# The gather-and-project stage of a two-layer transformer kernel: two token groups interleaved on VectorE, the key normalisation one group later, three PSUM pairs, and GpSimd's powers moved behind the 11th and 15th of 16 gathers

### What does this kernel compute?

```python
# the two groups of experts, top 2 of 32 each, brought back to the tokens and added to x
out = (out0 * TOP_K + out1 * TOP_K) / (TOP_K + TOP_K)
...
x = x + _gdn(_layernorm(x, ln1_g, ln1_b), Wq, Wk, Wv, Wb, Wg, Wo, bo)   # second layer
...
q = (x @ Wq).reshape(B, S, H, Dh) * Dh ** (-0.5)
k = (x @ Wk).reshape(B, S, H, Dh)
k = k / (jnp.linalg.norm(k, axis=-1, keepdims=True) + 1e-06)
v = (x @ Wv).reshape(B, S, H, Dh)
beta = jax.nn.sigmoid(x @ Wb)
g = jax.nn.sigmoid(x @ Wg)
```

### Which lines change?

The stage has the same arithmetic and the same 16 gathers in a group. On VectorE the order within a pass is now: sums and first moments of group t, the sum of squared keys of group t-2, bias of tiles 0 and 1 of group t-1, centring and second moments of group t, bias of tiles 2 and 3 of group t-1, key scaling of group t-2, last centring of group t. The projection has three PSUM pairs. GpSimd raises to the power after gathers 11 and 15 of the next group, and the squares move from GpSimd to ScalarE. VectorE, TensorE and ScalarE run this stage as straight code instead of a loop of two groups.

```diff
@@ -1411,7 +1411,7 @@
         length = ph.sb("length", [P, GT * H])
         inv_len = ph.sb("inv_len", [P, GT * H])
         ps_t = [ph.ps(f"ps_t{k}", [P, GP]) for k in range(KD)]
-        ps_p = [ph.ps(f"ps_p{i}", [P, 1024]) for i in range(2)]
+        ps_p = [ph.ps(f"ps_p{i}", [P, 1024]) for i in range(3)]
 
         gate = ph.sem("gate")
         consts_in = ph.sem("consts_in")
@@ -1461,42 +1461,37 @@
 
         @block.gpsimd
         def _(pool):
-            for s in (root_z, root_h, squared):
+            for s in (root_z, root_h):
                 s.prime(pool)
             pool.memset(neg_half[:, :], -0.5).then_inc(set_up, 1)
             pool.wait_ge(set_up, 1)
 
-            def fetch(t, tiles):
+            def fetch(t, first, last):
                 p = t % 2
                 pool.wait_ge(added.sem, added.before(t))
-                for i in tiles:
-                    for y in range(NY):
-                        g, k = divmod(y, TOPK)
-                        pool.indirect_dma_start(
-                            out=y_in[:, p, i, y, :], out_offset=None, in_=slots_y,
-                            in_offset=bass.IndirectOffsetOnAxis(ap=pos[:, t * GT + i, g, k:k + 1], axis=0)
-                        ).then_inc(y_landed.sems[p], 32)
-
-            def square(t):
-                k = pr[:, t % 2, :, D:2 * D]
-                pool.wait_ge(proj_kept.sem, proj_kept.at(t))
-                pool.wait_ge(k_done.sem, k_done.before(t, 1))
-                pool.tensor_tensor(sq[:, :, :], k, k, ALU.mult).then_inc(squared.sem, 1)
-
-
-            fetch(0, range(GT))
-            for t in range(N + 1):
-                if t + 1 < N:
-                    fetch(t + 1, range(GT // 2))
-                if t < N:
-                    pool.wait_ge(norm_z.sem, norm_z.at(t, 2 * GT + 1))
-                    pool.tensor_tensor(rstd[:, 0, :], veps[:, 0, :], neg_half[:, :], ALU.pow).then_inc(root_z.sem, 1)
-                    pool.wait_ge(norm_h.sem, norm_h.at(t, 2 * GT + 1))
-                    pool.tensor_tensor(rstd[:, 1, :], veps[:, 1, :], neg_half[:, :], ALU.pow).then_inc(root_h.sem, 1)
-                if t + 1 < N:
-                    fetch(t + 1, range(GT // 2, GT))
-                if t:
-                    square(t - 1)
+                for iy in range(first, last):
+                    i, y = divmod(iy, NY)
+                    g, k = divmod(y, TOPK)
+                    pool.indirect_dma_start(
+                        out=y_in[:, p, i, y, :], out_offset=None, in_=slots_y,
+                        in_offset=bass.IndirectOffsetOnAxis(ap=pos[:, t * GT + i, g, k:k + 1], axis=0)
+                    ).then_inc(y_landed.sems[p], 32)
+
+            def root(t, of, which, steps):
+                pool.wait_ge(of.sem, of.at(t, 2 * GT + 1))
+                pool.tensor_tensor(rstd[:, which, :], veps[:, which, :], neg_half[:, :], ALU.pow).then_inc(steps.sem, 1)
+
+            fetch(0, 0, GT * NY)
+            for t in range(N):
+                more = t + 1 < N
+                if more:
+                    fetch(t + 1, 0, 11)
+                root(t, norm_z, 0, root_z)
+                if more:
+                    fetch(t + 1, 11, 15)
+                root(t, norm_h, 1, root_h)
+                if more:
+                    fetch(t + 1, 15, GT * NY)
 
         @block.vector
         def _(v):
@@ -1523,23 +1518,36 @@
                     for i in range(GT):
                         if y:
                             v.wait_ge(added.sem, added.at(t, (y - 1) * GT + i + 1))
-                        before = x2[:, p, i, :] if y else flat(x1_sb[:, bass.ds(t * GT + i, 1), :])
+                        before = x2[:, p, i, :] if y else x1_sb[:, t * GT + i, :]
                         v.scalar_tensor_tensor(x2[:, p, i, :], y_in[:, p, i, y, :], w_c[:, p, i * NY + y:i * NY + y + 1],
                                                before, ALU.mult, ALU.add).then_inc(added.sem, 1)
-                v.wait_ge(added.sem, added.at(t))
-                layer_norm(v, t, norm_z, root_z, x2[:, p], z[:, p], stats[:, 0], mv[:, 0], veps[:, 0, :], rstd[:, 0, :], gate)
-                v.wait_ge(norm_z.sem, norm_z.at(t))
-                v.wait_ge(turned.sem, turned.before(t))
-                layer_norm(v, t, norm_h, root_h, z[:, p], hn[:, p], stats[:, 1], mv[:, 1], veps[:, 1, :], rstd[:, 1, :], gate)
-
-            def finish(t, p):
-                v.wait_ge(stored.sems[p], stored.before(t, p))
+
+            def moments(t, steps, src, which):
                 for i in range(GT):
+                    v.bn_stats(stats[:, which, i, :], src[:, i, :]).then_inc(steps.sem, 1)
+                for i in range(GT):
+                    v.wait_ge(steps.sem, steps.at(t, i + 1))
+                    hold(v, gate)
+                    v.bn_aggr(mv[:, which, i, :], stats[:, which, i, :]).then_inc(steps.sem, 1)
+                v.wait_ge(steps.sem, steps.at(t, 2 * GT))
+                v.tensor_scalar(veps[:, which, :], mv[:, which, :, 1], EPS, None, ALU.add).then_inc(steps.sem, 1)
+
+            def centre(t, steps, roots, src, dst, which):
+                v.wait_ge(roots.sem, roots.at(t))
+                for i in range(GT):
+                    v.tensor_scalar(dst[:, i, :], src[:, i, :], mv[:, which, i, 0:1], rstd[:, which, i:i + 1],
+                                    ALU.subtract, ALU.mult).then_inc(steps.sem, 1)
+
+            def add_bias(t, p, tiles):
+                for i in tiles:
                     v.wait_ge(projected.sem, projected.at(t, i + 1))
-                    v.tensor_tensor(pr[:, p, i, :], ps_p[i % 2][:, 0:PW], bias[:, :], ALU.add).then_inc(proj_kept.sem, 1)
+                    v.tensor_tensor(pr[:, p, i, :], ps_p[(t + i) % 3][:, 0:PW], bias[:, :], ALU.add).then_inc(proj_kept.sem, 1)
+
+            def lengths(t):
                 v.wait_ge(squared.sem, squared.at(t))
                 v.tensor_reduce(norm2[:, :], sq[:, :, :].rearrange("q n (h d) -> q (n h) d", h=H), X, ALU.add).then_inc(k_done.sem, 1)
 
+            def scale_keys(t, p):
                 v.wait_ge(root_k.sem, root_k.at(t))
                 v.tensor_scalar(root0[:, :], length[:, :], 1e-18, None, ALU.max).then_inc(k_done.sem, 1)
                 v.wait_ge(k_done.sem, k_done.at(t, 2))
@@ -1556,7 +1564,29 @@
                 k = pr[:, p, :, D:2 * D].rearrange("q n (h d) -> q n h d", h=H)
                 v.tensor_tensor(k, k, inv_len[:, :].rearrange("q (n h) -> q n h", n=GT).unsqueeze(3).to_broadcast([P, GT, H, HD]),
                                 ALU.mult).then_inc(k_done.sem, 1)
-            staged(v, N, combine, finish)
+
+            for t in range(N + 2):
+                p, late, pl = t % 2, t - 1, (t - 1) % 2
+                if t < N:
+                    combine(t, p)
+                    v.wait_ge(added.sem, added.at(t))
+                    moments(t, norm_z, x2[:, p], 0)
+                if t >= 2:
+                    lengths(t - 2)
+                if 1 <= t <= N:
+                    v.wait_ge(stored.sems[pl], stored.before(late, pl))
+                    add_bias(late, pl, (0, 1))
+                if t < N:
+                    centre(t, norm_z, root_z, x2[:, p], z[:, p], 0)
+                    v.wait_ge(norm_z.sem, norm_z.at(t))
+                    moments(t, norm_h, z[:, p], 1)
+                if 1 <= t <= N:
+                    add_bias(late, pl, (2, 3))
+                if t >= 2:
+                    scale_keys(t - 2, p)
+                if t < N:
+                    v.wait_ge(turned.sem, turned.before(t))
+                    centre(t, norm_h, root_h, z[:, p], hn[:, p], 1)
 
         @block.tensor
         def _(pe):
@@ -1578,42 +1608,61 @@
                     mm.then_inc(turned.sem, 1)
                 pe.wait_ge(h_ready.sem, h_ready.at(t))
                 for i in range(GT):
-                    pe.wait_ge(proj_kept.sem, proj_kept.at(t, i - 1))
+                    pe.wait_ge(proj_kept.sem, proj_kept.at(t, i - 2))
                     for a, b in HALVES:
                         for k in range(KD):
-                            mm = pe.matmul(ps_p[i % 2][:, a:b], h_t[:, k, i * P:(i + 1) * P], w_s[:, k, a:b],
+                            mm = pe.matmul(ps_p[(t + i) % 3][:, a:b], h_t[:, k, i * P:(i + 1) * P], w_s[:, k, a:b],
                                            start=(k == 0), stop=(k == KD - 1))
                     mm.then_inc(projected.sem, 1)
-            staged(pe, N, turn_and_project)
+            for t in range(N):
+                turn_and_project(t, t % 2)
 
         @block.scalar
         def _(act):
-            for s in (weights_at, kept, h_ready, root_k, sigmoid):
+            for s in (weights_at, kept, h_ready, root_k, sigmoid, squared):
                 s.prime(act)
 
-            def fetch(t, p):
+            def fetch(t):
                 act.wait_ge(added.sem, added.before(t))
                 hold(act, gate)
```

(42 more changed lines are left out.)

### What does the profiler show before the change?

How to read it: one execution, slowest core, us unless ns; L and a number is a source line. 1 busy time by engine, 2 the same in 40 slices (tenths; PEclk the granted TensorE clock), 3 DMA queues, 4 the chain that set the end, 5 groups by cost and what they waited for, 6 DMA issues and landing times. The chain is left out here.

```text
span 4666.7 us, 120429 instructions
## 1 busy us (share of the span) xinstructions
PE 3661.3 (78%) x41173; PEld 1987.8 (43%) x41175; DVE 2600.0 (56%) x5435; ACT 2042.9 (44%) x3979; POOL 1172.9 (25%) x2339
## 2 busy tenths in 40 slices
PE   5699999999999999532859744550769699589999
PEld 3233333333333333232636522440757566344578
DVE  5688888888888888470212266358245434334333
ACT  0077777777777777321424312220600122253322
POOL 3412222122222221117200165510533133211000
PEclk8799999999999999766979967555855699799999
DMA  1320000000000000314453333244722200320153
GB/s 48 114 109 0 0 0 0 0 0 0 0 1 0 0 0 1 99 34 160 157 175 118 116 99 110 94 133 123 248 76 75 72 9 0 107 103 0 36 189 127
DMA packets 262814, 319.47 MB, mean 68 GB/s; under 512 B 34144, under 2 KB 183904, under 8 KB 262624
## 3 DMA queue, kind: packets, MB, share of 16 engines
q1 hardware_dynamic: 229856, 275.50, 18.5%
q0 software_dynamic: 12288, 33.57, 2.2%
q10 hardware_dynamic: 20480, 8.40, 0.7%
HBM read 181.59 MB, written 135.79 MB: 68 GB/s over the span
## 5 line engine op out<-in xcount | busy, mean ns | idle before, releaser
L800 DVE TENSOR_REDUCE att_maxes<-att_ps_m 128x1 f32<-128x512 f32 x2048 | 1287.7, 684 | 310.1 <-PE att_ps_m L659 308.7
L764 ACT ACTIVATE att_prob<-att_ps_s 128x512 f32<-128x512 f32 x2048 | 1061.6, 604 | 328.4 <-PE att_ps_s L669 317.2
L669 PE MATMUL att_ps_s<-att_q_t,att_k_t 99*128 99x512 bf16 x2048 | 779.0, 381 | 26.3 <-ACT att_prob L764 17.9
L659 PE MATMUL att_ps_m<-att_k_t,att_q_t 96*128 96x512 bf16 x2048 | 788.2, 385 | 2.2 <-DVE att_maxes L800 0.2
L680 PE MATMUL att_ps_o<-att_prob,att_v_h 128*32 128x512 f32 x4096 | 566.3, 604 | 0.1
L659 PEld LDWEIGHTS att_ps_m<-att_k_t,att_q_t 96*128 96x128 bf16 x2048 | 198.9, 97 | 629.2 <-DVE att_maxes L800 498.1
L573 POOL CAST att_max_parts<-att_neg_max 128x4 bf16<-128x4 f32 x128 | 24.8, 194 | 1225.1 <-DVE att_neg_max L807 1225.1
L1368 DVE TENSOR_TENSOR experts_h<-experts_gs,experts_ps_g 128x128 f32<-128x128 f32 x192 | 55.3, 288 | 468.1 <-ACT experts_gs L1349 468.1
L669 PEld LDWEIGHTS att_ps_s<-att_q_t,att_k_t 99*128 99x128 bf16 x2048 | 199.3, 98 | 257.8 <-ACT att_prob L764 68.7
L1321 PE MATMUL experts_ps_g<-w_gu,experts_x_t 128*128 x768 | 219.5, 409 | 33.8 <-ACT experts_x_t L1345 16.9
L1584 PE MATMUL comb_ps_p<-comb_w_s,comb_h_t 128*128 128x512 f32 (+1 forms) x256 | 110.4, 593 | 128.1 <-DVE comb_pr L1539 121.6
(11 more groups left out here) (353 smaller groups left out, 6437.5 us busy)
## 6 DMA issues: line engine op xcount, KB each, us to landing
slots_x<-zeros SPq DMA_DIRECT2D x97, 256.0 KB, 3.3
experts_xs<-slots_x SPq DMA_DIRECT2D x48, 512.0 KB
slots_y<-experts_y SPq DMA_DIRECT2D x48, 512.0 KB
logits_t<-sstat_logit SPq DMA_DIRECT2D x64, 256.0 KB
xf_t<-logits_t SPq DMA_DIRECT2D x8, 2048.0 KB
proj<-comb_pr SPq DMA_DIRECT2D x8, 1600.0 KB
mix_pr<-proj SPq DMA_DIRECT2D x32, 400.0 KB
w_d<-in_L_ffn_wd SPq DMA_DIRECT2D x2, 4096.0 KB, 20.4
```

Of the source, the lines that this page charges most:

```text
L659: pe.matmul(ps_m[bank(p, i)][:, :], q_t[0:PAIRS, p, tile * P:(tile + 1) * P], k_t[0:PAIRS, p, c * W:(c + 1) * W], start=True, stop=True).t ...
L669: pe.matmul(ps_s[bank(p, i)][:, :], k_t[0:ROWS, p, tile * P:(tile + 1) * P], q_t[0:ROWS, p, chunk * W:(chunk + 1) * W], start=True, stop=T ...
L764: nc.scalar.activation(prob[:, i % (RING * GK), :], ps_s[bank(p, i)][:, :], ACT.Exp, scale=SCALE).then_inc(expd.sem, 1)
L800: v.tensor_reduce(maxes[:, p, tile, c:c + 1], ps_m[bank(p, i)][:, :], X, ALU.max).then_inc(reduced.sem, 1)
```

### How long did it take before?

| what | value |
|---|---|
| time, median of 3 runs | 4677.17 us |
| profiled execution's own time | 4668.41 us |
| its span | 4666.7 us |
| TensorE busy over the span | 3661.3 us (78%) |
| VectorE busy | 2600.0 us (56%) |
| ScalarE busy | 2042.9 us (44%) |
| GpSimd busy | 1172.9 us (25%) |
| granted TensorE clock, mean | 0.863 of full speed |
| first gather of the stage issued | at 2660.1 us of the span |
| last VectorE instruction of the stage begins | at 2954.82 us |
| sums of the first group begin on VectorE | at 2681.89 us |
| those of the second, and the eighth group | at 2710.67 us, and 2904.15 us |

### What did the forecast say?

Bound: GpSimd at 23.6 us a group, VectorE's order nearly as tight. Six periods 40 us, second group about 5, tail 3 to 5: about 49 us off 4677 us, predicting 4628 us, 4612 to 4652 us in 8 of 10.

### What happened to the run time?

The kernel now needs 1.1% less time.

| | before | after |
|---|---|---|
| time, median | 4673.85 us (4669.04 to 4679.22) | 4622.91 us (4615.77 to 4624.49) |
| ratio of the times | | 0.9890, 95% interval 0.9878 to 0.9903 |
| span of the profiled execution | 4666.7 us | 4620.5 us |
| first sums of the stage begin | 2681.89 us | 2685.64 us |
| period of a group, six periods | 32.2 us | 27.0 us (162.05 / 6) |

The kernel became 51 us faster, by its medians. The stage itself gave 40.1 us of that in the traces, and the code behind it, which was not touched, 9.8 us. The code ahead of the stage, not touched either, took 3.8 us longer in the trace after, so the two spans differ by 46.2 us. Among the eight traces used here the first sums begin anywhere between 2678.8 and 2685.6 us: an account by stretches is good to a few us.

The account below looks back on a forecast made before the run.

Parts of the forecast that it names:

- The main cause: Stage before the change: order sets 32.2 us a group, no engine full; VectorE waits 48.4 us in all for projected tiles.
- GpSimd as the new floor: GpSimd's work in a group, without the squares, bounds the period: 25.5 - 1.9 = 23.6 us; 25 to 26.5 us expected.
- the price of a gather: GpSimd's work taken as before: 20.9 us a group plus about 0.3 us of issue before each of 16 gathers.
- The six periods: Six group periods of the stage: 25 to 26.5 us each, saving 6 to 7 us in each, 40 us.
- The earlier second group: Start of the stage's second group: about 5 us sooner, with only one gather left behind the last power.
- The tail: The stage's end, 51.90 us: loses a stall for tiles, gains one more group's keys, 3 to 5 us less.
- The way to the other side: Projection at half clock throughout: four tiles about 22 us, 33 to 34 us a group, kernel about 4688 us; slower: 0.03.

### Why was the prediction right, and where a term was not?

**The main cause held.** The forecast said that the order of work, not a full engine, set 32.2 us a group, and that giving VectorE other work while TensorE projects would free it. With VectorE's old order put back and every other part of the change kept, the stage took 286.9 us instead of 247.9 us (288.1 us before), and the ratio to the kernel before was 0.9974 instead of 0.9890. The new order is thus worth 39 us, by the trace and by the times: it is the main cause of the 51 us. VectorE's waits for tiles fell from 48.4 to 15.2 us. The 39 us hold with the other parts in place; the new order alone, put into the kernel before, was not run.

**GpSimd as the new floor held, its size did not.** The forecast took 23.6 us of GpSimd work a group and a period of 25 to 26.5 us. Measured were 26.6 us of work and a period of 27.0 us. That GpSimd sets it was shown from two sides: the squares of the keys put back on it (1.9 us a group) lengthened the period by 1.8 us and the kernel by 14 us; powers moved earlier took away VectorE's wait for them and still made the kernel 17 us slower, because GpSimd stood still meanwhile. The step that failed is the price of a gather: the forecast took GpSimd's 20.9 us of work a group as they stood, with gathers at 1.081 us each in those six periods, and at 1.245 us each they make 2.6 of the missing 3.0 us. In the order before, GpSimd stood 26.9 us in six periods for variances, and a gather held up by VectorE could cost time that would have been waiting anyway; with VectorE's old order put back into the finished kernel the gathers took 1.005 us each. In the new order GpSimd never stands, so its gathers run on while VectorE makes the group's sixteen sums, each with two inputs from SBUF, and a gather held early in that row delays all behind it: one of 6.02 us ended 0.8 us behind the last sum, where an undisturbed one takes 0.95 us. In each of the six periods one gather was held for 3.26 to 6.02 us, together 21.7 us more than undisturbed ones. With 12 of the 16 sums cut to 16 of 256 columns the mean fell to 1.016 us and the period from 27.0 to 23.4 us, 21.9 us in six periods and all of it in the gathers. The Trainium skill, "SBUF — State Buffer", section "SBUF: two separate sides", says that VectorE and GpSimd share a port pair as an exclusive lock, and names VectorE instructions with two SBUF inputs among those that take it, against a GpSimd instruction that reads SBUF. The trace agrees in that the held gather ends only behind the row of such sums. A lock held for one instruction does not by itself give the rest: the row is sixteen instructions long, and some gathers that began within one took 1.2 and 1.3 us. Whether each sum took the lock anew ahead of the waiting gather was not tried.

**The terms, one by one.** The six periods were to give 40 us and gave 31.4 us (193.48 to 162.05 us). The earlier second group was to give 5 us and gave 3.6 us. The tail, from the first sums of the eighth group on, was to give 3 to 5 us and gave 5.1 us. That is 40 us instead of 49 us.

**The rest came from a place the forecast did not look at.** The code behind the stage, unchanged, took 1686.9 us instead of 1696.8 us, in the traces. Seven kernels that run this stage as straight code took 1684.5 to 1686.9 us there, the one trace with the loop 1696.8 us; with straight code alone put into the kernel before, it was 1684.5 us. The times bear it out: with the old order put back the kernel was still 0.26% (12 us) faster than before, though its stage was only 1.2 us shorter. Seven or eight of those microseconds lie in the recurrence of the second layer: from its first to its last matmul 241.9 us before, 234.3 us after, and 233.6 us with straight code alone. In the list of waits of that stretch VectorE waits for TensorE 54.3 us before, and 46.6 us after:

```profile
DVE chain_state L2268 <- PE chain_ps_u L2241: 54.3, 227, 3.1
```

```profile
DVE chain_state L2317 <- PE chain_ps_u L2290: 46.6, 202, 2.9
```

The loss of the kernel before lies at the start of this loop. Here are its first 30 us and the next 170 us, before and after, with the instructions on the tile that VectorE updates; the third column of counts is VectorE's updates:

```profile
core 0: us, PE busy (x) PEld busy (x) DVE busy (x), PEclk, DMA share, GB/s
3411.30:3441.30 30.00, 5.97 (x256) 4.31 (x256) 4.57 (x16) 0.50 0.17 43
3441.30:3611.30 170.00, 69.18 (x3072) 49.09 (x3072) 54.78 (x192) 0.50 0.29 73
```

```profile
3377.05:3407.05 30.00, 7.92 (x352) 5.73 (x352) 6.53 (x23) 0.50 0.20 50
3407.05:3577.05 170.00, 69.73 (x3104) 49.60 (x3104) 55.05 (x194) 0.50 0.30 74
```

The kernel before makes 16 updates in the first 30 us; the seven kernels with straight code make 23 or 24. After that all eight make 192 to 194 in 170 us. Seven updates at that pace are 6.2 us, most of the 7.6. In those first 30 us TensorE stands still several times while it waits for nothing that the profile shows: five times and 11.7 us in all before, four times and 7.9 us after, five times and 8.3 us with straight code alone. In the same 30 us, and at no other time in the loop, the DMA queue for instructions moves packets, six in each of these three traces:

```profile
q8 instruction: 6, 0.10, 1.4%
```

So the gain of 51 us came close to the forecast's 49 us because two errors of 9 and 10 us cancel. That was luck: the cause of the second is nowhere in the forecast. That straight code in the stage brings it was shown by the kernel with straight code alone, one trace against the one trace of the loop; its time agrees, 2.8 us above the kernel before with a stage 10.1 us longer. Why it does so is open: that the loops lie elsewhere in memory and are fetched differently was not tried. The Trainium skill, "Runtime: NRT & Kernel Launch", section "Instruction fetch mechanics", says that a taken branch to a page of code that isn't held costs a fetch. The traces agree in that packets on the instruction queue and standstills of TensorE come in the same 30 us; that a branch caused either, no run here shows.

**What the other parts carried.** Two PSUM pairs instead of three gave a ratio of 0.9887 against 0.9890, no difference. With the new order in place, the squares on ScalarE are worth 14 us and the later powers 17 us (12.0 and 15.4 us of the stage), since both unburden the full GpSimd. Straight code alone gave 1.0006: 12 us won behind the stage were paid by 10 us in it, where VectorE waited 1.35 us a group more for the root, whose table ScalarE loaded later. In the new order the root is taken far ahead and this wait is gone. Pairs, powers and squares together, in the old order with straight code, were worth 11 us of the stage (298.2 to 286.9 us). The worths of the parts do not add up, as each was measured with the others in place.

**The way to the other side did not come.** The forecast's strongest danger was a projection at 1.2 GHz throughout, 22 us for four tiles. The eight groups took 12.5 to 14.1 us each, with a granted clock of 0.79 of 2.4 GHz over one of them, so that only a part of it ran at 1.2 GHz. Over the six periods the clock was 0.74 (0.72 before), and VectorE waited 2.5 us in all for tiles.

### What carries over to other kernels?

When no engine is full, count each engine's work in a group and look for the one that will be full once the waits are gone; then price its instructions as they run beside their new neighbours, not by the mean of the old order. A wait that a queue-bound engine causes on another is no loss in itself: here 30 of the 34 us that VectorE waited for a power could be taken away, and the kernel became slower, because GpSimd now stood still. Compare also the stages that a change does not touch; where several variants agree on a difference there, it belongs to the result.

### What was not expected of the hardware?

- An indirect gather issued by GpSimd takes 0.95 us of it alone and up to 6.02 us when it begins within a row of sixteen VectorE sums with two inputs from SBUF; it then ends 0.8 us behind the row. Of the gathers within such a row, one or two may take 1.2 to 1.3 us first. Which one is held was not settled. A gather beside the scaling of the keys, one VectorE instruction with two inputs from SBUF that ended at 2774.83 us in the kernel before, took 1.77 us and ended at 2775.65 us, again 0.8 us behind.
- A loop whose code was not changed took 3% less (241.9 to 234.3 us) when a stage ahead of it was written out as straight code. Most of the difference lies in its first 30 us, in which the instruction queue moves six packets and TensorE stands still for up to 2.75 us at a time with nothing to wait for; behind them the loop ran at the same pace in all eight kernels.
- With the old order written out, ScalarE loaded its table for the root only behind the sums, and VectorE waited 1.35 us a group longer than in the loop.
